# Mixing matrices written out in full and brought in by DMA during the recurrence, with the bias as a row of its own, rectification on VectorE and row transfers from two queues

## The edit

The full matrices are now laid out in memory by the host, 97 rows by 27,648 columns, the bias as row 96; a plane of ones in row 96 of the spectrum goes with it. They are brought into the core's memory in 72 pieces of 384 columns, each by two DMAs (96 rows, and the bias row apart), all from SyncE: 52 pieces during the recurrence, one behind every fourth step, into tiles whose contents are no longer needed; 18 pieces in the block of the output product; and 2 more at its end, once its last product is made. The DMAs that cleared pads before the recurrence, the bias DMAs in the forward transform and the load of the compact weights are gone. In the mixing the writing out, the copy of the spectrum, the identity products and the TensorE clock-keeping products at the block's start are gone; VectorE rectifies; ScalarE and SyncE each issue one of a step's two transfers. The products run over 97 rows in place of 128.

```diff
-        pads = [(arena[C:P, 0:11520], 5), (scratch[C:P, 0:gates_at], 2), (work[C:P, 1, 0:first_free], 1)]
+        def load_mix(sp, n, signal):
+            columns = slice(n * width, (n + 1) * width)
+            sp.dma_start(mix_place[n][0:C, :], A["mix_full"][0:C, columns]).then_inc(signal, 16)
+            sp.dma_start(mix_place[n][C:C + 1, :], A["mix_full"][C:C + 1, columns]).then_inc(signal, 16)
+
         with nc.Block() as block:              # the recurrence
             @block.sync
             def _(sp):
-                for pad, parts in pads:
-                    width = pad.shape[1] // parts
-                    for q in range(parts):
-                        sp.dma_start(pad[:, q * width:(q + 1) * width], A["blank"][:, 0:width]).then_inc(cleared, 16)
-                sp.wait_ge(cleared, 16 * sum(parts for _, parts in pads))
+                sp.dma_start(spec_all[C:C + 1, :], A["plane_one"]).then_inc(cleared, 16)
+                for n in range(FREE_IN_RECURRENCE):
+                    sp.wait_ge(saved, 4 * (n + 1))
+                    load_mix(sp, n, mix_loaded[0])
+                sp.wait_ge(cleared, 16)
+                sp.wait_ge(mix_loaded[0], 32 * FREE_IN_RECURRENCE)
...
         with nc.Block() as block:              # the output product
             @block.sync
             def _(sp):
+                for n in range(FREE_IN_RECURRENCE, FREE_BEHIND_STATES + 2):
+                    load_mix(sp, n, mix_loaded[1])
+                sp.wait_ge(out_done, IMAGES)
+                for n in range(FREE_BEHIND_STATES + 2, len(mix_place)):
+                    load_mix(sp, n, mix_loaded[1])
                 sp.wait_ge(loaded["mix"], counts["mix"])
...
         with nc.Block() as block:              # the forward transform
             @block.sync
             def _(sp):
-                parts = CORNERS * 2
-                for r in range(parts):
-                    sp.dma_start(mix_out[r * IMAGES:(r + 1) * IMAGES, :],
-                                 bass.AP(A["mix_b"].tensor, r * mix_out.shape[1], [[0, IMAGES], [1, mix_out.shape[1]]])).then_inc(bias_loaded, 16)
-                sp.wait_ge(bias_loaded, 16 * parts)
+                sp.wait_ge(mix_loaded[1], 32 * (len(mix_place) - FREE_IN_RECURRENCE))
...
         with nc.Block() as block:              # mixing and inverse transform
-            @block.gpsimd                      # set_blocks of every third step
...
             @block.vector
             def _(dve):
-                        set_blocks(dve, k, turn).then_inc(w_ready[turn], 3)
...
+                for k in range(steps):
+                    dve.wait_ge(mix_done, k + 1)
+                    dve.tensor_scalar(mix_out[:, k * step_cols:(k + 1) * step_cols], MIX_BANK[k % 3][:, 0:step_cols], 0.0, None, ALU.max)\
+                       .then_inc(relu_done, 1)
...
             @block.tensor
             def _(pe):
-                keep_clock(pe, bank[7], zeros)
-                        pe.wait_ge(w_ready[j], i + 3 - j)
-                        pe.wait_ge(spec_ready, i + 1)
-                        at_least(pe, relu_done, i - 2)
-                        pe.matmul(MIX_BANK[j][:, 0:step_cols], ident[:, :], mix_out[:, bass.ds(i * step_cols, step_cols)],
-                                  start=True, stop=False, skip_group_check=True)
-                                    op = pe.matmul(MIX_BANK[j][g * 2 * IMAGES:(g + 1) * 2 * IMAGES, r * C:(r + 1) * C],
-                                                   spec_step[:, j, at:at + 2 * IMAGES], full_w[j][:, 2 * f + q, :],
-                                                   start=False, stop=(q == 1), skip_group_check=True)
+                for k in range(steps):
+                    at_least(pe, relu_done, k - 2)
+                    for r in range(ROUNDS):
+                        for q in range(2):
+                            for g in range(CORNERS):
+                                f = r * CORNERS + g
+                                at = (k * FSTEP + f) * PLANES + (1 - q) * IMAGES
+                                op = pe.matmul(MIX_BANK[k % 3][g * 2 * IMAGES:(g + 1) * 2 * IMAGES, r * C:(r + 1) * C],
+                                               spec_all[0:C + 1, at:at + 2 * IMAGES],
+                                               mix_place[k * PIECES + f // 2][:, (f % 2 * 2 + q) * C:(f % 2 * 2 + q + 1) * C],
+                                               start=(q == 0), stop=(q == 1), skip_group_check=True)
+                    op.then_inc(mix_done, 1)
...
             @block.scalar
             def _(act):
-                        act.activation(spec_step[:, turn, :], spec_all[:, bass.ds(k * FSTEP * PLANES, FSTEP * PLANES)], ACT.Copy)\
-                        act.activation(mix_out[:, bass.ds(i * step_cols, step_cols)], MIX_BANK[j][:, 0:step_cols], ACT.Relu)\
+                for k in range(steps):
+                    act.wait_ge(relu_done, k + 1)
+                    move(act, k, 1)
...
             @block.sync
             def _(sp):
                 for k in range(steps):
                     sp.wait_ge(relu_done, k + 1)
+                    move(sp, k, 0)
```

More of the change, by code:

```diff
@@ L141, in build @@
         v_exp = arena[:, 0:4 * 2 * PAIRS * 2 * HD].rearrange("p (j v) -> p j v", j=4)
-        mix_out = arena[:, 11536:11536 + FREQS // CORNERS * C]
-        x_spat = arena[:, 11536:11536 + TILES * C].rearrange("p (t c) -> p t c", c=C)
+        mix_out = arena[:, 11520:11520 + FREQS // CORNERS * C]
+        x_spat = arena[:, 11520:11520 + TILES * C].rearrange("p (t c) -> p t c", c=C)
         x_norm_t = sb("x_norm_t", [P, TOK, IMAGES])
@@ L148, in build, with early @@
         pick = sb("pick", [P, CHAINS * IMAGES])
-        ema = sb("ema", [P, 2, 2, P])
+        MIX_COLS = FSTEP * 2 * C
+        dead_early = sb("dead_early", [P, 9 * MIX_COLS])
+        taken = [0]
+        def early(n):
+            taken[0] += n
+            return dead_early[:, taken[0] - n:taken[0]]
+        ema = early(2 * 2 * P).rearrange("p (a b n) -> p a b n", a=2, b=2)
         dft = sb("dft", [P, HALVES, SPEC])
-        idft = sb("idft", [P, SPLITS, HALVES, P])
+        idft = sb("idft", [C, SPLITS, HALVES, P])
         slot_mask = sb("slot_mask", [P, SLOTS])
         win_mask = sb("win_mask", [P, 2])
-        block_mask = sb("block_mask", [C, NB])
         cols = sb("cols", [C, NCOLS])
@@ L157, in build @@
         b2_rows = sb("b2_rows", [P, 3, C])
-        conv_in = sb("conv_in", [P, 3, INNER])
-        conv_k = sb("conv_k", [P, PASSES, INNER])
-        conv_w = sb("conv_w", [P, PASSES, INNER])
+        conv_in = early(3 * INNER).rearrange("p (a i) -> p a i", i=INNER)
+        conv_k = early(PASSES * INNER).rearrange("p (a i) -> p a i", i=INNER)
+        conv_w = early(PASSES * INNER).rearrange("p (a i) -> p a i", i=INNER)
         conv_out = sb("conv_out", [C + 1, 2, C])
[L163 to L172, removed]
+        up_w = [early(HIDDEN)[0:C, :], early(HIDDEN)[0:C, :], sb("up_w2", [C, HIDDEN])[:, :]]
+        down_w = [early(HK * C).rearrange("p (k c) -> p k c", c=C) for _ in range(2)] + [sb("down_w2", [P, HK, C])[:, :, :]]
+        qkv_w = early(3 * C)
+        proj_w = early(2 * C).rearrange("p (k c) -> p k c", c=C)
+        bias_raw = early(WIN * HEADS).rearrange("p (m h) -> p m h", h=HEADS)
+        bias = early(WIN * HEADS).rearrange("p (h m) -> p h m", m=WIN)
+        gru_in = early(2 * C)[0:C, :].rearrange("p (k c) -> p k c", c=C)
+        gru_wih = early(2 * CHAINS * GATES)[0:C, :].rearrange("p (k j g) -> p k j g", k=2, g=GATES)
+        gru_w = sb("gru_w", [P, 2 * CHAINS * GATES])
+        gru_wx, gru_wh = (gru_w[:, q * CHAINS * GATES:(q + 1) * CHAINS * GATES].rearrange("p (j g) -> p j g", g=GATES) for q in range(2))
         gru_z = sb("gru_z", [P, 2, C])
         gru_out = sb("gru_out", [P, 2, C])
-        mix_w = sb("mix_w", [C, FREQS, 2, BS])
         stats = Stats(sb, "stats")
@@ L179, in build @@
         rows = [x_rows[:, j, :].rearrange("p (t c) -> p t c", c=C) for j in range(2)]
-        h_cols = sb("h_cols", [P, 2, BANK])
+        h_cols = early(2 * BANK).rearrange("p (j n) -> p j n", j=2)
         work = sb("work", [P, 2, 1728])
@@ L256, in _ @@
                                                   ("L3_conv_mlp_w1", "L3_conv_mlp_w2", "L3_conv_mlp_b2"))):
-                    load(sp, "mlp", mlp_w1[:, j, :], A[w1])
-                    load(sp, "mlp", mlp_w2[:, j, :, :], A[w2].rearrange("(k p) c -> p k c", p=P))
+                    load(sp, "mlp", up_w[j], A[w1])
+                    load(sp, "mlp", down_w[j], A[w2].rearrange("(k p) c -> p k c", p=P))
                     load(sp, "mlp", b2_rows[:, j, :], bass.AP(A[b2].tensor, 0, [[0, P], [1, C]]))
@@ L284, in _ @@
                 load(sp, "mix", idft[:, :, :, :], A["idft"])
-                load(sp, "mix", block_mask[:, :], A["block_mask"])
-                load(sp, "mix", mix_w[:, :, :, :], A["mix_w"])
                 sp.wait_ge(loaded["out"], counts["out"])
@@ L579, in step @@
```

(90 more changed lines are left out.)

## The program it belongs to

```python
xn = _layernorm(x, norm1_w, norm1_b)
xf = jnp.fft.rfft2(xn, axes=(1, 2), norm='ortho')        # 16 x 9 = 144 frequencies
xf = xf.reshape(B, h, w // 2 + 1, NB, BS)                # 8 blocks of 12 channels
o1 = jnp.einsum('bhwni,hwnio->bhwno', xf, w1c) + b1c     # w1c, b1c complex
o1 = complex(relu(o1.real), relu(o1.imag))
xs = jnp.fft.irfft2(o1.reshape(B, h, w // 2 + 1, C), s=(h, w), norm='ortho')
hdn = gelu(_layernorm(xs, norm2_w, norm2_b) @ mlp_w1 + mlp_b1)
return xs + residual + hdn @ mlp_w2 + mlp_b2
```

## Baseline

| | before |
|---|---|
| time, median of three runs | 1111.22 us |
| the profiled execution's own time | 1112.74 us |
| its span in the profile | 1111.0 us |
| mean granted clock of TensorE | 0.972 |
| PE busy | 1006.2 us (91%) |
| DVE busy | 605.7 us (55%) |
| ACT busy | 489.0 us (44%) |
| POOL busy | 308.4 us (28%) |
| DMA, mean over the span | 19 GB/s |

### Its profile

One profiled execution on the slowest core, in us unless ns is written; L12 is line 12 of the kernel. 1 busy time (PEld: TensorE's weight loads), 2 busy tenths in 40 slices (PEclk: granted clock), 3 DMA queues, 4 the chain that ended last, 5 costly groups with the idle time before them and its releaser, 6 DMA issues. The chain is left out here.

```text
span 1111.0 us, 48581 instructions
## 1 busy us (share of the span) xinstructions
PE 1006.2 (91%) x21310; PEld 733.8 (66%) x21310; DVE 605.7 (55%) x2174; ACT 489.0 (44%) x1518; POOL 308.4 (28%) x710
## 2 busy tenths in 40 slices
PE   5999999898888897899999999999999998897898
PEld 4999867466666574666666666666666665864556
DVE  6444753589998435344444444445544544368541
ACT  1212554477777545344444444344444444044253
POOL 1000011378888210111111111233333333105320
PEclk9999999999999997899999999999999999579999
DMA  6600000000000001200000000000000000041101
GB/s 223 166 1 2 1 15 1 1 2 3 2 2 2 1 1 33 46 5 4 5 4 5 4 4 5 4 5 4 4 5 4 4 5 5 1 64 37 30 15 43
DMA packets 14139, 21.43 MB, mean 19 GB/s; under 512 B 9110, under 2 KB 11592, under 8 KB 13416
## 3 DMA queue, kind: packets, MB, share of 16 engines
q1 hardware_dynamic: 13172, 16.04, 6.0%
q10 hardware_dynamic: 756, 2.28, 0.5%
HBM read 14.97 MB, written 1.57 MB: 15 GB/s over the span
## 5 line engine op out<-in xcount | busy, mean ns | idle before, releaser
L1009 PE MATMUL bank<-gru_wx,x_norm_t 128*16 128x96 f32 x4096 | 155.1, 248 | 3.8 <-issue 3.8
L1123 DVE TENSOR_TENSOR scratch<-scratch,bank 128x96 f32<-128x96 f32 x256 | 65.0, 254 | 145.2 <-ACT scratch L1082 138.8
L1082 ACT ACTIVATE scratch<-bank 128x96 f32<-128x96 f32 x256 | 64.3, 251 | 180.2 <-PE bank L1015 180.2
L1015 PE MATMUL bank<-gru_wh,scratch 128*16 128x96 f32 x4096 | 136.5, 250 | 0.8 <-DVE scratch L1130 0.4
L1015 PE MATMUL bank<-gru_wh,work 128*16 128x96 f32 x4096 | 136.9, 250 | 0.0
L1015 PEld LDWEIGHTS bank<-gru_wh,scratch 128*16 128x16 f32 x4096 | 74.6, 95 | 61.5 <-DVE scratch L1130 58.3
L1130 DVE TENSOR_TENSOR scratch<-bank,work 96x64 f32<-96x64 f32 x256 | 56.4, 220 | 94.6 <-PE bank L1061 94.6
L1055 PE MATMUL bank<-pick,scratch 128*32 128x64 f32 x1536 | 80.3, 231 | 27.2 <-DVE scratch L1123 18.2
L1055 PEld LDWEIGHTS bank<-pick,scratch 128*32 128x32 f32 x1536 | 39.1, 108 | 91.9 <-DVE scratch L1123 91.4
L1009 PEld LDWEIGHTS bank<-gru_wx,x_norm_t 128*16 128x16 f32 x4096 | 96.0, 97 | 4.1 <-issue 4.1
L1015 PEld LDWEIGHTS bank<-gru_wh,work 128*16 128x16 f32 x4096 | 78.0, 96 | 25.6 <-issue 0.5
(11 more groups left out here) (149 smaller groups left out, 1938.8 us busy)
## 6 DMA issues: line engine op xcount, KB each, us to landing
arena<-in_mix_b SPq DMA_DIRECT2D x8, 216.0 KB, 9.2
arena<-arena SPq DMA_DIRECT2D x36, 48.0 KB
arena<-in_x_nat ACTq DMA_DIRECT2D x4, 384.0 KB, 4.8
x<-in_x_win SPq DMA_DIRECT2D x1, 1536.0 KB
out_x<-x SPq DMA_DIRECT2D x8, 192.0 KB, 1.9
arena<-in_blank SPq DMA_DIRECT2D x5, 288.0 KB, 6.0
mix_w<-in_mix_w SPq DMA_DIRECT2D x1, 1296.0 KB, 12.9
gru_wih<-in_gru_wih SPq DMA_DIRECT2D x2, 432.0 KB, 5.0
```

The lines of the kernel that those rows point to most:

```text
L1009: pe.matmul(out[32 * c:32 * c + IMAGES, :], x_norm_t[:, s if c < 2 else TOK - 1 - s, :], gru_wx[:, c, gate * C:(gate + 1) * C], start=True ...
L1015: op = pe.matmul(out[32 * c:32 * c + IMAGES, :], state[:, c, :], gru_wh[:, c, gate * C:(gate + 1) * C], start=start, stop=stop, skip_group ...
L1082: act.activation(reset, R_PS, ACT.Sigmoid).then_inc(factors_ready, 1)
L1123: dve.tensor_tensor(gated, reset, N_PS, ALU.mult).then_inc(gated_ready, 1)
```

## Measured

Faster: a run takes 1.6% less time than it did.

The changed kernel takes 1094.17 us (median of four runs, 1092.15 to 1095.13) against 1111.01 us before: a ratio of 0.9839, 95% interval 0.9808 to 0.9869, 16.8 us less. The profiled execution took 1094.58 us, its span is 1092.8 us against 1111.0 us.

What follows compares the result with a forecast made beforehand. The prediction took writing out matrices in the mixing block to bound the kernel: 1111.2 - 22.6 (mixing) + 0.9 (DMAs behind the output product) + 0.5 (contention) = 1090.0 us, range 1086 to 1096.

Steps and rivals of the forecast that it cites:

- The main cause: Mixing block: writing out matrices sets the pace, not the products; 37.3 us falls to about 14.7, so 22.6 us go.
- the transfers should not take that back: Mixing into inverse transform: all 36 transfers need about 9 us of 14.7, and the last rows have about 5 us to land.
- the length of the mixing: Mixing block: 18 steps of 0.80 us are 14.4 us, with start-up about 14.7 us.
- the pieces in the recurrence: Recurrence: 52 pieces of 147 KB meet a chain of waits that uses no DMA; 0.5 us allowed for contention in all.
- strongest way to the other side: Recurrence: pieces' writes or fetching slow steps by 0.13 us, 27 us over 208, ending at 1117 us; slower given 0.03.
- the DMAs behind the output product: End of output product's block: four issues of 0.45 us end near 980.9, so the barrier comes about 0.9 us later.

## Afterwards

### Why the prediction was right on the whole, and where it was wrong

**The main cause.** The kernel went from 1111.0 to 1094.2 us because TensorE no longer waits for matrices to be written out: the time from the opening of the mixing block to the first product of the inverse transform fell from 37.3 to 16.65 us, 20.6 us. The prediction named this and forecast 14.7 us. Waiting is not the whole of it. Where the matrices were ready, a step of the kernel before took TensorE 1.32 us, so its 18 steps could not have come under about 24 us; the matrices alone are thus worth at most about 13.5 us, an estimate, and the other 7 us need the bias row in place of the products with the identity (0.52 us a step) and the quicker remaining products. No run made these changes one at a time. The prediction read the pace from VectorE alone, busy 22.96 of 24.00 us; TensorE's longest waits there, 1.28 us in every third step, were for the matrices that GpSimd wrote.

The time, 1094.2 us, lies in the predicted range of 1086 to 1096, but 4 us above the forecast 1090.0, and that is partly luck: two errors of opposite sign, 6 us too long in the recurrence and 8 us too short in the inverse transform. Had the recurrence not become shorter, for a reason that the prediction does not have, the kernel would have taken some 1098 to 1100 us and missed the range (an estimate, from 3.9 us in the medians and 6.0 us in the profiles).

**Missed: "the transfers should not take that back".** They took back 8.0 us, 25.8 us for the inverse transform's block in place of 17.8. The failed step read capacity from the DMA share: 0.18 over 24 us for about 18 transfers was taken as 0.24 us of the engines for each, 9 us for 36 (the records have 20 transfers in that stretch, which by the same reading would be less still). In fact the 36 took 26 us from the first issue to the last landing, about 0.7 us each, at a share of 0.56 to 0.67. When the mixing was held back by its matrices, it offered a transfer every 0.9 us and this limit did not show; offered one every 0.46 us, it did. The cause lies in how they write: each puts 48 KB into 8 rows. With the same 48 KB sent into 128 rows the kernel took 1086.6 us, and with half of the bytes into the same 8 rows 1086.0 us, both without any wait; with half of the transfers left out it took 1086.7 us. Whether it is the 8 rows or the DMA engines that serve them stays open: with 128 rows a transfer also left 16 packets of 4 bytes in the trace in place of 8, which fits twice as many engines on each. With both transfers of a step from one queue it took 1094.8 us, so the second queue gave nothing. Of the 8.0 us, 5.0 are waiting, and about 2.5 are the clock: after 4.4 us without work TensorE was granted 0.51 of full speed, the 1.2 GHz level, for some 5 us, and its 32 remaining products took 13.0 us against 10.5 at full clock.

The Trainium skill (SBUF — State Buffer, "Door 1: The DMA port swizzle") says that groups of four neighbouring partitions share one of 16 DMA ports and that a port carries 27.2 GB/s; 8 rows would be two ports, an estimate of 54 GB/s or 0.90 us for 48 KB if one transfer at a time were served. The trace has about 70 GB/s (48 KB in 0.7 us), so it agrees that 8 rows are slow and not with the figure, which is too low; successive transfers go to other rows and can overlap, which no run here took apart. On the queues the Trainium skill (DMA: Bandwidth & Descriptors, "Rules for kernel authors") says that spreading DMAs over issuing engines only saves issue time; the 1094.8 us with one queue agree.

**Mis-sized: the length of the mixing.** 18 steps of 0.80 us and the start-up should have given 14.7 us; it is 16.65 us. The products themselves were faster than forecast, 0.66 us a step or 11.9 us. What lengthens it are gaps of up to 1.2 us in TensorE's own issue after each 256 instructions. With only 3 of the 36 transfers left the mixing still took 16.0 us, most of the time 256 instructions in 3.47 us, and with 18 left 15.45 us. So the traffic explains at most 1.2 us of the excess over the 11.9 us. The rest is the supply of instructions, which the prediction did not count: each gap ended 1.2 to 1.5 us after a 16 KB packet of the instruction queue had landed. No run tested this with fewer instructions. The Trainium skill (Runtime: NRT & Kernel Launch, "Instruction fetch mechanics") says that the sequencer refills in blocks of 16 KiB, 256 instructions, by DMA, and calls the cost mostly hidden; the trace agrees with the block, 256 instructions from gap to gap and packets of 16 KB, and here the cost is not hidden.

**Missed: the recurrence, which the prediction had 0.5 us longer.** It became 6.0 us shorter (505.3 to 499.3 us). The prediction spoke of the pieces that the change adds and not of the eight pad-clearing DMAs that it removes. Those had filled the DMA engines as the recurrence began (a share of 1.01), TensorE had then waited 3.83 us for instructions, and its clock had dropped to 0.66 in the mean of the ten microseconds after 450. The fifth step was done 16.9 us after the first product and after the change 11.2 us, so almost all of the gain lies there. With these DMAs merely spread out in the kernel before, its recurrence took 499.3 us as well, and the whole 1106.7 us against 1110.6, which is 3.9 us by the medians (3 to 6 by the interval) and less than the profiled executions show.

**Right: the pieces in the recurrence cost nothing to speak of.** With 52 of them the recurrence is as long as without (499.3 us both). The "strongest way to the other side", 0.13 us a step, did not happen; but its mechanism, data traffic that holds up the instruction stream, is the one that the kernel before had suffered from at another place.

**Right: the DMAs behind the output product.** Forecast +0.9 us, measured +0.5 us. Issuing took 0.35 us each and not 0.45.

Summed over the profiles: -0.8 - 6.0 + 0.5 + 0.7 - 20.6 + 8.0 = -18.2 us, the 18.2 us by which the span shrank. The -0.8 us ahead of the recurrence and the +0.7 us of the forward transform are no effects of the change: the kernel before with its pad clearing spread out has both. The +0.7 us lies in the clock-keeping products at the stage's start, which took 4.38 us before and 5.11 after.

### What to carry to other kernels

When a producer is made twice as fast, compute anew what its consumer's transfers need, from bytes and destination rows and not from the DMA share: a share of 0.2 or 0.3 did not mean that room was left, and transfers into 8 rows were held to about 70 GB/s while the same bytes into 128 rows made no queue. Look at what a change removes as carefully as at what it adds, above all bulk DMAs at the start of a stage that runs many unrolled instructions; spreading them behind the steps is a fix of three lines. And a wait of TensorE can cost more than its length: behind the one of 4.4 us the products ran at half clock and lost 2.5 us more.

### What the runs showed of the hardware that was not expected

- TensorE ran short of instructions with little data traffic: small products with a weight load each came at 256 instructions in 3.47 to 4.02 us, with gaps of 0.6 to 1.2 us between. With half of the row transfers it was 3.47 us throughout, with hardly any 3.47 to 4.01 us.
- About the same rate, 78 and 79 GB/s, stood at a DMA share of 0.31 from one queue and of 0.67 from two.
- 2 MB of loads at once, at 204 GB/s, left TensorE without instructions for 3.83 us, while 52 pieces of 147 KB, one per four steps, left the recurrence's length unchanged at 499.3 us.
